# Attention with routing: x and context side by side, less finishing work on VectorE, zero blocks and weight splits spread

## What was changed

- x (normalised) and the context lie side by side in one tensor with a slot for every tile, so squares, high parts and scaled values take one instruction over both instead of two, and the norm no longer waits for a ring slot.
- The finish of a tile selects only the denominators (two operations), shuffles and inverts them, and multiplies both head groups of the PSUM sums by the inverse and by per-row factors that hold mask and gate. The two products are then added, and added to x: on GpSimd for tiles 0 to 8, on VectorE from tile 9. TensorE's wait for a free mix buffer moves to the two products.
- The copy of the transposed norm goes from VectorE to ScalarE, at the end of its step.
- 16 instead of 6 experts are split in the routing tail, two a step; 16 instead of 26 are left beside the shared expert. The raw ring has 3 slots instead of 2.
- The 32 zero blocks, written after all weight loads before, are written four behind each of the last eight experts' loads.

```diff
         c.ones8, c.zeros = sb("ones8", [P, P]), sb("zeros", [P, XW])
-        ctx_in = sb("ctx_in", [P, NT, D])
-        xn = sb("xn", [P, SLOTS, D])
+        both = sb("both", [P, NT, 2, D])
+        xn, ctx_in = both[:, :, 0, :], both[:, :, 1, :]
         square = sb("square", [P, 2, 2, D])
...
         probs = sb("probs", [P, UNITS, 2, KT, D])
-        tmp = sb("tmp", [P, 5, D])
+        tmp = sb("tmp", [P, 3, D])
+        part = sb("part", [P, 2, 2, D])
+        mine_rows = sb("mine_rows", [P, 2])
         c.X = sb("X", [P, NT, D])
         context_in = [sem("context_in0"), sem("context_in1")]
         xn_ready, square_ready, sums_ready = sem("xn_ready"), sem("square_ready"), sem("sums_ready")
         floored_ready, inverse_ready, log_ready = sem("floored_ready"), sem("inverse_ready"), sem("log_ready")
         unit_ready, high_ready, split_ready = sem("unit_ready"), sem("high_ready"), sem("split_ready")
         turned, turned_out = sem("turned"), sem("turned_out")
-        stored, spilled = sem("stored"), sem("spilled")
+        stored, spilled, rows_gated = sem("stored"), sem("spilled"), sem("rows_gated")
         q_in, k_in = [sem(f"q_in{n}") for n in range(SLOTS)], [sem(f"k_in{n}") for n in range(SLOTS)]
         vals_ready = sem("vals_ready")
         scored, exped, weighed = sem("scored"), sem("exped"), sem("weighed")
-        sel, den_ready, rec_ready, out_ready = sem("sel"), sem("den_ready"), sem("rec_ready"), sem("out_ready")
+        added, den_ready, rec_ready, out_ready = sem("added"), sem("den_ready"), sem("rec_ready"), sem("out_ready")
+        SUMMED = 9
         STEPS = NT + AHEAD + 2
...
         load_and_constants(nc, c, i, ctx_in, context_in, vals)
+
+        def add_parts(with_engine, eng, t):
+            eng.wait_ge(out_ready, 2 * t + 2)
+            with_engine.tensor_tensor(part[:, t % 2, 0, :], part[:, t % 2, 0, :], part[:, t % 2, 1, :], ALU.add).then_inc(added, 1)
+            eng.wait_ge(added, t + 1)
+            with_engine.tensor_tensor(c.X[:, t, :], part[:, t % 2, 0, :], c.X[:, t, :], ALU.add).then_inc(x_ready, 1)
+
         block = ctx.enter_context(nc.Block())
...
                     pool.wait_ge(sums_ready, t - 1)
-                nc.gpsimd.tensor_tensor(square[:, r, 0, :], xn[:, r4, :], xn[:, r4, :], ALU.mult)
-                nc.gpsimd.tensor_tensor(square[:, r, 1, :], ctx_in[:, t, :], ctx_in[:, t, :], ALU.mult).then_inc(square_ready, 1)
+                nc.gpsimd.tensor_tensor(square[:, r, :, :], both[:, t, :, :], both[:, t, :, :], ALU.mult).then_inc(square_ready, 1)
...
-                nc.gpsimd.tensor_tensor(split[:, r, 0, 0, :], xn[:, r4, :], inverse[:, r, 0, :], ALU.mult)
-                nc.gpsimd.tensor_tensor(split[:, r, 1, 0, :], ctx_in[:, t, :], inverse[:, r, 1, :], ALU.mult).then_inc(high_ready, 1)
+                nc.gpsimd.tensor_tensor(split[:, r, :, 0, :], both[:, t, :, :], inverse[:, r, :, :], ALU.mult).then_inc(high_ready, 1)
...
             route.prepare_gpsimd(pool)
-            staggered(flat([(2, high), (0, squares), (3, fill)]) + route.gpsimd(pool), 7, STEPS)
+            staggered(flat([(2, high), (0, squares), (3, fill)]) + [(AHEAD + 2, SUMMED, lambda t: add_parts(nc.gpsimd, pool, t))]
+                      + route.gpsimd(pool), 7, STEPS)
...
                         if past(t, 2):
-                            pe.wait_ge(sel, UNITS * (t - 1))
+                            pe.wait_ge(out_ready, 2 * (t - 1))
                     for j in range(QUADS):
...
-            rstds, exps = route.scalar(act)
+            rstds, exps, copies = route.scalar(act)
             stages = []
...
                     stages += rstds
+                if w == 7:
+                    stages += copies
             staggered(stages, 0, STEPS)
         @block.vector
         def _(dve):
+            for g, rows in enumerate((c.low_rows, c.high_rows)):
+                nc.vector.tensor_tensor(mine_rows[:, g:g + 1], rows[:, :], c.gate[:, 0:1], ALU.mult).then_inc(rows_gated, 1)
+            dve.wait_ge(rows_gated, 2)
+
             def norm(t, r4):
-                if past(t, SLOTS):
-                    dve.wait_ge(square_ready, t - SLOTS + 1)
-                    dve.wait_ge(unit_ready, t - SLOTS + 1)
-                    dve.wait_ge(high_ready, t - SLOTS + 1)
-                nc.vector.tensor_scalar(xn[:, r4, :], c.X[:, t, :], c.stats[:, t, 0:1], c.rstd[:, bass.ds(t, 1)],
+                nc.vector.tensor_scalar(xn[:, t, :], c.X[:, t, :], c.stats[:, t, 0:1], c.rstd[:, bass.ds(t, 1)],
                                         ALU.subtract, ALU.mult).then_inc(xn_ready, 1)
...
                     dve.wait_ge(split_ready, t - 1)
-                nc.vector.tensor_tensor(unit[:, r, 0, :], xn[:, r4, :], inverse[:, r, 0, :], ALU.mult)
-                nc.vector.tensor_tensor(unit[:, r, 1, :], ctx_in[:, t, :], inverse[:, r, 1, :], ALU.mult).then_inc(unit_ready, 1)
+                nc.vector.tensor_tensor(unit[:, r, :, :], both[:, t, :, :], inverse[:, r, :, :], ALU.mult).then_inc(unit_ready, 1)
...
-                nc.vector.tensor_scalar(tmp[:, 0, :], b, c.high_rows[:, 0:1], None, ALU.mult).then_inc(sel, 2)
-                nc.vector.tensor_scalar(tmp[:, 1, :], a, c.high_rows[:, 0:1], None, ALU.mult).then_inc(sel, 2)
-                dve.wait_ge(sel, 8 * t + 4)
-                nc.vector.scalar_tensor_tensor(out=tmp[:, 1, :], in0=b, scalar=c.low_rows[:, 0:1], in1=tmp[:, 1, :],
-                                               op0=ALU.mult, op1=ALU.add).then_inc(sel, 2)
-                dve.wait_ge(sel, 8 * t + 6)
-                nc.vector.scalar_tensor_tensor(out=tmp[:, 0, :], in0=a, scalar=c.low_rows[:, 0:1], in1=tmp[:, 0, :],
-                                               op0=ALU.mult, op1=ALU.add).then_inc(sel, 2)
-                nc.vector.stream_shuffle(tmp[:, 2, :], tmp[:, 1, :], [(n + 16) % 32 for n in range(32)]).then_inc(den_ready, 1)
-                dve.wait_ge(den_ready, t + 1)
-                nc.vector.reciprocal(tmp[:, 3, :], tmp[:, 2, :]).then_inc(rec_ready, 1)
+                nc.vector.tensor_scalar(tmp[:, 0, :], a, c.high_rows[:, 0:1], None, ALU.mult).then_inc(den_ready, 1)
+                dve.wait_ge(den_ready, 3 * t + 1)
+                nc.vector.scalar_tensor_tensor(out=tmp[:, 0, :], in0=b, scalar=c.low_rows[:, 0:1], in1=tmp[:, 0, :],
+                                               op0=ALU.mult, op1=ALU.add).then_inc(den_ready, 1)
+                dve.wait_ge(den_ready, 3 * t + 2)
+                nc.vector.stream_shuffle(tmp[:, 1, :], tmp[:, 0, :], [(n + 16) % 32 for n in range(32)]).then_inc(den_ready, 1)
+                dve.wait_ge(den_ready, 3 * t + 3)
+                nc.vector.reciprocal(tmp[:, 2, :], tmp[:, 1, :]).then_inc(rec_ready, 1)
                 dve.wait_ge(rec_ready, t + 1)
-                nc.vector.tensor_tensor(tmp[:, 4, :], tmp[:, 0, :], tmp[:, 3, :], ALU.mult).then_inc(out_ready, 1)
-                dve.wait_ge(out_ready, t + 1)
-
-                nc.vector.scalar_tensor_tensor(out=c.X[:, t, :], in0=tmp[:, 4, :], scalar=c.gate[:, 0:1],
-                                               in1=c.X[:, t, :], op0=ALU.mult, op1=ALU.add).then_inc(x_ready, 1)
-
-            r0, r1, r2, r3, r4, r5, r6 = route.vector(dve)
-            staggered(flat([(0, norm)]) + r0 + flat([(3, low)]) + r1 + flat([(2, scale)]) + r3 + flat([(AHEAD + 2, finish)]) + r5
-                      + flat([(1, floor)]) + r6 + r2 + r4, 0, STEPS)
+                if 2 <= t:
+                    dve.wait_ge(x_ready, t - 1)
+                for g, of_group in enumerate((a, b)):
+                    nc.vector.scalar_tensor_tensor(out=part[:, t % 2, g, :], in0=of_group, scalar=mine_rows[:, g:g + 1],
+                                                   in1=tmp[:, 2, :], op0=ALU.mult, op1=ALU.mult).then_inc(out_ready, 1)
+                if t >= SUMMED:
+                    if t == SUMMED:
+                        dve.wait_ge(x_ready, SUMMED)
+                    add_parts(nc.vector, dve, t)
+
+            r0, r1, r2, r3, r4, r5 = route.vector(dve)
+            staggered(flat([(0, norm)]) + r0 + flat([(3, low)]) + r1 + flat([(2, scale)]) + r2 + flat([(AHEAD + 2, finish)]) + r4
+                      + flat([(1, floor)]) + r5 + r3, 0, STEPS)
...
-        return per_chunk(STATS + last(0), rstd), per_chunk(NORM + 1 + last(0), exponential)
+        def keep_turned(t):
+            act.wait_ge(s.x_turned, t + 1)
+            if t >= 2:
+                act.wait_ge(s.logit_ready, t - 1)
+            nc.scalar.copy(xt[:, t % 2, :, :], turned).then_inc(s.xt_ready, 1)
+
+        return per_chunk(STATS + last(0), rstd), per_chunk(NORM + 1 + last(0), exponential), [(NORM, NT, keep_turned)]
...
                                     ALU.subtract, ALU.mult).then_inc(s.xn_ready, 1)
-
-        def keep_turned(t):
-            dve.wait_ge(s.x_turned, t + 1)
-            if t >= 2:
-                dve.wait_ge(s.logit_ready, t - 1)
```

(35 more changed lines are left out.)

## The program it belongs to

```python
    def _L0_xattn_ref(q, k, v):
...
        qn = _l2norm(qh, axis=-2)
        kn = _l2norm(kh, axis=-2)
        qk = ALPHA * jnp.einsum('bhdq,bhdk->bhqk', qn, kn)
        sm = jax.nn.softmax(qk, axis=-1)
        out = jnp.einsum('bhqk,bhdk->bhdq', sm, vh)
        return out.reshape(B, Dv, Tq)
...
        scores = jax.nn.sigmoid(x @ gate_w)
        topk_w, topk_i = jax.lax.top_k(scores, TOP_K)
        topk_w = topk_w / (jnp.sum(topk_w, axis=-1, keepdims=True) + 1e-20)
        combine = jnp.sum(jax.nn.one_hot(topk_i, N_EXP, dtype=topk_w.dtype) * topk_w[..., None], axis=1)
        g = jnp.einsum('td,edf->tef', x, wg)
        u = jnp.einsum('td,edf->tef', x, wu)
        act = jax.nn.silu(g) * u
        routed = jnp.einsum('tef,efd,te->td', act, wd, combine)
        shared = jax.nn.silu(hidden_states @ sg) * (hidden_states @ su) @ sd
        return routed + shared
...
    x = x + jnp.tanh(g_xattn[0]) * _L0_xattn_ref(_layernorm(x, axis=-1), ctx_2048, ctx_2048)
    x = x + jnp.tanh(g_ffn[0]) * _L0_ffn_ref(_layernorm(x, axis=-1), ...)
```

## Baseline

| what | value |
|---|---|
| median of 3 runs | 950.97 us |
| profiled execution, own time | 950.14 us |
| its span | 948.4 us |
| mean granted TensorE clock | 0.816 of full speed |
| TensorE, VectorE, ScalarE, GpSimd busy | 702.6, 549.8, 410.1, 336.1 us |
| attention steps, first to last tile added to x | 59.9 to 265.1 us |
| first weight split of ScalarE to the end of the last | 273.60 to 370.96 us |
| first input load of the routed experts issued | 404.62 us |

### Profiler output for the unedited kernel

How to read it: one execution, slowest core, us unless ns; L and a number is a source line. 1 busy time by engine, 2 the same in 40 slices (tenths; PEclk the granted TensorE clock), 3 DMA queues, 4 the chain that set the end, 5 groups by cost and what they waited for, 6 DMA issues and landing times. The chain is left out here.

```text
span 948.4 us, 16287 instructions
## 1 busy us (share of the span) xinstructions
PE 702.6 (74%) x4569; PEld 469.7 (50%) x4569; DVE 549.8 (58%) x1398; ACT 410.1 (43%) x779; POOL 336.1 (35%) x447
## 2 busy tenths in 40 slices
PE   1698877798622667379999999950694899869997
PEld 0232222222221334268888888840463778647775
DVE  4566785566587332036666666635897557764443
ACT  2598776554212444124545454420224445362222
POOL 4643332553267730015555555541211032120000
PEclk9798997555555797769999999975655999979999
DMA  5223321351156764645454545409661000000001
GB/s 178 79 82 98 115 79 65 126 193 53 52 158 183 205 192 132 173 111 159 144 158 142 167 141 160 112 22 370 239 253 68 0 1 1 0 1 1 23 22 44
DMA packets 98798, 106.71 MB, mean 113 GB/s; under 512 B 33717, under 2 KB 87050, under 8 KB 98080
## 3 DMA queue, kind: packets, MB, share of 16 engines
q1 hardware_dynamic: 85376, 77.82, 28.1%
q0 software_dynamic: 10752, 25.84, 7.5%
q10 hardware_dynamic: 2592, 2.10, 0.7%
HBM read 67.17 MB, written 47.13 MB: 121 GB/s over the span
## 5 line engine op out<-in xcount | busy, mean ns | idle before, releaser
L1173 POOL DMA_INDIRECT yt_dram<-XS,target x128 | 125.9, 984 | 165.4 <-ACT XS L1258 103.1
L434 ACT ACTIVATE probs<-ps 128x1024 f32<-128x1024 f32 x128 | 123.6, 1027 | 35.8 <-PE ps L377 35.5
L743 POOL DMA_INDIRECT xs_dram<-XS,slots x96 | 98.6, 1027 | 68.6 <-DVE XS L886 40.6
L392 PE MATMUL ps<-probs,vals 128*32 128x256 f32 x1024 | 104.3, 490 | 20.1 <-DVE tmp L495 20.1
L642 PE MATMUL ps<-big,xh 128*128 x256 | 77.3, 302 | 7.1 <-issue 7.1
L643 PE MATMUL ps<-big,xh 128*128 x256 | 72.9, 285 | 0.0
L644 PE MATMUL ps<-big,xl 128*128 x256 | 71.2, 278 | 0.0
L377 PE MATMUL ps<-q,k 32*128 32x256 f16 x512 | 60.1, 323 | 8.6 <-ACT probs L434 6.2
L1267 DVE TENSOR_TENSOR xl<-ps,xh 128x512 fp32r<-128x512 f32 x64 | 44.2, 691 | 37.3 <-ACT xh L1237 36.2
L642 PEld LDWEIGHTS ps<-big,xh 128*128 128x128 f32 x256 | 49.8, 194 | 15.1 <-issue 14.9
L1032 PE MATMUL ps<-shared_w,xt 128*128 128x384 f32 x64 | 33.4, 658 | 28.0 <-ACT xt L1068 28.0
(11 more groups left out here) (273 smaller groups left out, 1766.5 us busy)
## 6 DMA issues: line engine op xcount, KB each, us to landing
XS<-xs_dram SPq DMA_DIRECT2D x128, 134.5 KB
parts_in<-yt_dram SPq DMA_DIRECT2D x16, 768.0 KB, 5.6
xs_dram<-xs_dram SPq DMA_DIRECT2D x32, 134.5 KB, 2.9
split_dram<-split SPq DMA_DIRECT2D x16, 256.0 KB, 2.3
k<-split_dram SPq DMA_DIRECT2D x64, 64.0 KB, 2.5
q<-split_dram SPq DMA_DIRECT2D x64, 64.0 KB, 2.3
raw<-L_ffn_wg SPq DMA_DIRECT2D x32, 96.0 KB, 2.2
raw<-L_ffn_wu SPq DMA_DIRECT2D x32, 96.0 KB, 2.6
```

Source lines behind the costliest of these rows:

```text
L392: mm = nc.tensor.matmul(mix(r)[32 * j:32 * j + 32, mine // 2, :], vals[:, r4, k, mine, j, :], probs[:, w - k + j // 2, j % 2, k, :], start ...
L434: nc.scalar.activation(probs[:, w, :, :, :], scores(w % 2), ACT.Exp, scale=ALPHA).then_inc(exped, 1)
L743: nc.gpsimd.indirect_dma_start(out=c.xs_dram, out_offset=bass.IndirectOffsetOnAxis(ap=slots[:, t, j:j + 1], axis=0), in_=c.XS[:, t, :], in ...
L1173: nc.gpsimd.indirect_dma_start(out=c.yt_dram, out_offset=bass.IndirectOffsetOnAxis(ap=target[:, s // 2 % META, s % 2 * 2 + n:s % 2 * 2 + n ...
```

## Forecast, written ahead of the run

The prediction took only attention and dispatch, both before the routed experts' first input load at 404.62 us, to change. It summed 951 + 4 (attention) + 0 (dispatch) = 955 us, range 936 to 968.

## Timing with the edit

The edit cost 1.5% of the run time.

The kernel after takes 966.9 us (median of 4 runs, 965.05 to 969.48) against 951.3 us before in the same rounds. The ratio is 1.0147, with a 95% interval of 1.009 to 1.0204, so it is slower by about 1.5%.

A forecast was written before the change was run, and what follows sets the result against it.

The forecast's parts named there:

- the sum: Whole kernel: 951 us before, plus 4 for attention, plus 0 for dispatch, gives 955 us.
- The attention loses about 4 us: Attention: later buffer release in four rank steps, about 2.5 us each, costs 10 us; 6 us credited back; about +4 us.
- The gain of 6 us credited: Attention: VectorE no longer waits for the turned norm (22.7 us in all) nor copies it (0.42 each); 6 us credited.
- The spread zero blocks make a load take 5.3 us: Dispatch, last eight experts: four zero blocks (3.9 us) with a load (1.4 us) make 5.3 us per expert.
- The tail: Routing tail: sixteen splits add ten times 0.82 us to a nearly full VectorE, so it ends near 309.
- The last weights land near 365: Dispatch: with the tail ending near 309, the last weights land near 365, with eight shared tiles still to come.
- the drain: Shared expert after the last weights: 23 us seen before and five more tiles of 3.5 us, giving about 405.
- The dispatch, from the first weight load to the experts' start, comes out even: Dispatch: 10 us gained by hiding the zero blocks is eaten by fewer tiles hidden behind the weights; about 0.
- eaten by fewer tiles hidden behind the weights: Dispatch: eight shared tiles remain after the last weights land, cancelling the 10 us gain from the zero blocks.
- Nothing changes behind the experts' start: Routed experts: nothing changes behind their first input load, issued at 404.62 us in the kernel before.
- the faster side, 936 us: Dispatch: blocks cost SyncE less, last weights land by 345, dispatch ends near 386; 936 us; faster by over 1% 0.23.

## Review

### Why the prediction was right in its direction, and where it missed

The forecast was 955 us in a range of 936 to 968. It held a change within 1% likeliest, and slower by over 1% likelier than faster by as much. The kernel took 966.9 us against 951.3, slower by 1.5%: inside the range near its upper end, with some 12 us of the 16 not in the sum.

The main cause is the spreading of the 32 zero blocks over the last eight weight loads. SyncE issues both, in order. With four blocks behind it, a load takes SyncE 5.85 us; the last loads came 2.6 us apart in the kernel before, and 2.1 us apart with the blocks behind the last load and three raw buffers. The last eight weight splits, and every shared-expert step that holds one, wait for that. With the blocks put back behind the last load and all else of the change kept, the kernel took 937.7 us: 29.2 less than the 966.9 of the changed kernel, and 1.6% less than the kernel before (ratio 0.984, interval 0.9785 to 0.9895). Spreading the blocks in the kernel before and changing nothing else made it slower as well, at 965.4 us (ratio 1.0136, interval 1.0069 to 1.0202). The cost depends on where the slow splits fall: with 6 experts split in the routing tail instead of 16 the spreading cost 14.3 us (939.6 to 953.9) instead of 29.2, as fewer shared tiles are left behind the last split.

Step by step:

- *The attention loses about 4 us, since the mix buffer is freed behind the reciprocal.* Right in mechanism. In a step in which VectorE reads the ranks, TensorE's wait for the buffer went from 4.95 to 7.01 us, +2.06 where 2.5 was forecast, and all such waits up to 300 us from 20.1 to 31.7 us. The attention ended 5.6 us later. The gain of 6 us credited against that was not there: with the old finish put back the first weight load came at 266.7 us, against 269.3 and 267.0 in two traces of kernels with all of the old attention, so the rest of the attention change gains 2.5 us at most. One reason shows in the waits: VectorE no longer waits 22.7 us for the turned norm, but its wait ahead of the norm for the inverse deviations that ScalarE computes grew from 10.4 to 24.1 us with the old finish and to 37.8 in the kernel after.
- *The spread zero blocks make a load take 5.3 us.* Right in mechanism and 10% too small. The forecast added four blocks of 0.97 to a load of 1.4; measured were 2.7 for the four copies, 1.6 for the load and 1.55 without an issue, where four row numbers are read, 5.85 in all. From the first load with blocks (333.0) to the last split it was 45.7 us, 3 more than eight times 5.3.
- *The tail, the rest of the routing behind the attention, grows by ten splits of 0.82 us and ends near 309.* This term was mis-sized. The tail went from 30.3 to 45.2 us, +14.9 where +9.5 was forecast, and ended at 320.1, attention included. The sum counted VectorE's own work alone. Within the tail VectorE waited six times for ScalarE's casts, 9.1 us in all, where it waited for none before, and ScalarE in turn waited for the weights, mostly 1.3 to 1.9 us each.
- *The last weights land near 365, and the drain takes 23 + 5 x 3.5 = 40.5 us.* The drain, from the last split to the end of the shared expert, measured 38.0 us. The last split came at 378.7, 13.7 us late: 5.6 from the attention, which the forecast added apart, 5.4 from the tail and about 3 from the pace.
- *The dispatch, from the first weight load to the experts' start, comes out even.* It lost 9.5 us. That is the 5.4 and the 3 us of the two mis-sized terms, and 3.1 us from the end of the shared expert to the experts' start, which the drain's 2.5 us less nearly make up for. The sentence that the gain is "eaten by fewer tiles hidden behind the weights" was right as a mechanism: with 6 splits in the tail and the blocks still spread, the shared expert ended 23.0 us after the last split instead of 38.0, and the kernel took 953.9 us.
- *Nothing changes behind the experts' start.* That stretch was 546.0 us against 543.8. In the six experiments it was 542.7 to 544.8. The 2 us are not explained.

What the forecast did not see is how much the change gave away. It has no term for the third raw buffer, and that is the largest gain of the change. Taken one on top of the other the parts measured, as ratios to the kernel before: the joined tensors and the copy on ScalarE 0.9972, with the new finish 1.0013, with the third raw buffer 0.9845, with 16 splits in the tail 0.984, with the zero blocks spread 1.0147. In microseconds that is 951.9, 955.8, 939.6, 937.7 and 966.9; only the third and the last step are clear of the noise, -16 and +29. The forecast named the faster side, 936 us, as the case in which the blocks cost SyncE less. That time was reached another way, by the third buffer and without blocks between the loads. It brings the last split to 351.7 us, so the burst of 32 us runs beside the shared expert and no longer behind it.

The Trainium skill, page "DMA: Bandwidth & Descriptors", section "Anatomy of one DMA — SWDGE (gpsimd) path", says that semaphore waits are made on the issuing sequencer before dispatch, while the DMA engines only consume their queues. The trace agrees in so far as the time was lost on the issuing side: weights that were issued landed in a median of 2.5 us with the copies between and 3.0 without. It was not a semaphore wait, though, but SyncE's own issues and register reads. The same page of the Trainium skill, section "Issuing engines are not separate DMA queues", calls the sequencer time for starting a DMA usually small relative to the DMA. For a single DMA that holds here, with 0.46 to 0.59 us of SyncE for one weight DMA against a median of 2.5 us to its landing. It is the sum that grows past the spacing of the loads: seven issues and the reads take SyncE 5.85 us.

### What to carry to other kernels

- Work moved "into the gaps" of a queue must fit the gaps of the engine that issues it. Before moving DMAs between loads, add up issue time and register reads for one period and compare with the spacing of the loads. Here 2.1 to 2.6 us of spacing got 5.85 us of issue, and a burst of 32 us that would have been hidden became a 29 us loss.
- Where two parts of a change touch the same chain, run the two by two. Here 16 instead of 6 splits in the routing tail made no difference clear of the noise with the zero blocks behind the last load (937.7 and 939.6 us) and cost 13 us with the blocks between the loads (966.9 and 953.9). The second comparison alone points at the splits as the cause.
- Measure each part of a change that holds several. A third raw buffer was worth 16 us (955.8 to 939.6), and the loss from the zero blocks hid it.
- If an operation frees a buffer that another engine waits for, count the whole chain up to the release, not only the operations that were saved: two selecting operations fewer, but a shuffle, a reciprocal and two products ahead of the release, cost TensorE 2 us more in a step with ranks (4.95 to 7.01 us).

### What the runs showed of the hardware that was not expected

- An issue of the weights' first DMA took SyncE a median of 0.57 us right behind the register-addressed copies, and of 0.37 us in the kernel with the copies behind the last load.
- Between the weights' last DMA and the first copy, where four row numbers are read into registers, SyncE issued nothing for 1.93 us (346.92 to 348.85) in one period and 1.55 us (353.21 to 354.76) in the next. With the 2.7 us of the four copies, a block costs SyncE 1.06 us; in the burst, which reads eight numbers at a time, it was 31.2 / 32 = 0.97 us.
- Copies of 134.5 KB from DRAM to DRAM, four in each 5.85 us, did little or nothing to the time to landing of the weights between them: a median of 2.5 us, against 2.2 for the last loads of the kernel before and 3.0 with three raw buffers and no copies between.
